# Sparse attention of a vision tower on full tiles of 128 tokens, with probabilities divided before they are turned

## The chip, the cores and the metric

The kernel runs on one core of a Trainium2 chip. The metric is the device time of one execution in microseconds; the times below are medians of several runs on the chip.

## What is computed

Two transformer layers over 64 images of 49 tokens (3136 tokens, 192 columns each): patch embedding, a group attention with a neuron layer (top 4 of 128 neurons), then the sparse attention that is changed here and a mixture of 8 experts. Cut to what the change touches (`_L1_attn_ref`), with 12 heads of 16 columns, on the normalised tokens of each image:

```python
qkv = x @ qkv_w.T + qkv_b                 # (64, 49, 576) -> q, k, v by 12 heads
attn = (q @ k.T) / temperature            # 49 x 49 a head
# per row, scores below the 24th largest (half of the 49) are left out
out = softmax(kept scores) @ v
h = h + out @ proj_w.T + proj_b
```

The kernel finds the 24th largest of each row of 49 by three rounds of the eight largest.

## The kernel before, in words

The program is a chain of stages, each a block in which the five engines run their own instruction lists and meet by semaphores; a stage begins when every engine has ended the one ahead. Bank names are PSUM banks; nearly all data is float32, so a matmul shows as two records in a trace.

**The stage ahead, `combine_restored`.** VectorE first fills the gaps between images in three tiles (`clear_gaps`, L548), then for 5 groups of 5 token tiles sums four parts of each token (L1602) and normalises the rows (L502). TensorE turns the rows (L513), ScalarE lifts them into `m.xt` (L521), and `Projection` makes queries and keys: `project` (L570) does one turn of 8 images as 4 outputs of two matmuls over 392 columns, `take` (L587) lifts each output with its bias into `m.qt` or `m.kt`, where each image has a slot of 64 columns, and copies the rows themselves into such slots (`m.xs`, L583). Turns 5, 6 and 7 are left out here: `LateProjection` does their 12 outputs in the next stage, one after each of the pairs 2 to 13 (L662, L671).

**The changed stage, `sparse_attention`.** The work is tiled by 32 pairs of images: image b of a pair has the partitions 64 b to 64 b + 48 of a tile of 128, so 98 of 128 rows are in use. For each pair:
- GpSimd `blocks` (L1841): keys of each image times a mask by head, 2 images x 2 chunks of 6 heads, into a ring of two pairs.
- TensorE `scores` (L1772): per chunk and image, queries (64 columns) against the 294 columns of the key block, into bank halves; ScalarE lifts them (L1959).
- VectorE `select`: in each of 12 heads the eight largest (L1884), replaced by a low value (L1889), three rounds, then a mask of the scores at or above the last (L1915). In between it makes the shift of the exponential (L1900).
- ScalarE: 12 exponentials, one a head, each with its own shift (L1968).
- GpSimd `keep`: exponentials times mask (L1851).
- TensorE `turn_probs` (6 transposes, L1796), lifted by ScalarE (L1986, L1987); `heads` (L1808) against value blocks that carry a column of ones, so that the sums of the probabilities come out beside the heads; VectorE `scale` takes the reciprocal (L1922) and multiplies (L1929); TensorE turns the heads (L1814) and ScalarE lifts them (L1995).
- TensorE `values` (L1782 for both images in place, L1786 for the two with their halves exchanged), spread by ScalarE (L1980).

TensorE's order is written out in one loop: turn_probs(i-1), turn_heads(i-2), scores(i+1), heads(i-1), values(i), a late step. VectorE does select(i), then scale(i-1); GpSimd blocks(i+2), keep(i); ScalarE lifts probabilities and heads of earlier pairs, then the exponentials, the next scores and the values. The lists of VectorE, GpSimd and ScalarE are loops over two pairs.

The stage behind, `output_projection`, reads the heads from `m.at` (L950).

Of the kernel before, what the change touches and what calls it, by code (L numbers as in the profile page):

```python
# [20 lines left out]
U32 = mybir.dt.uint32  # L21

P = 128
# [25 lines left out]

ROUNDS = 7  # L50
# [484 lines left out]
class Projection:  # L535
# [7 lines left out]
    def __init__(self, p, m, name, w, bias, loaded, lifted, late=()):  # L543
        self.late = late
# [13 lines left out]
    def project(self, pe, g):  # L558
# [4 lines left out]
        for c in self.turns(g):  # L563
            if c in self.late:
                continue
# [8 lines left out]
    def take(self, act, g):  # L574
# [68 lines left out]


class LateProjection:

    TURNS = range((TURNS - 1) * GROUP * P // Projection.N - 1, IMAGES // Projection.PER)  # L650
    STEPS = 4 * len(TURNS)
    FIRST_PAIR = TURNS[0] * Projection.PER // 2

    def __init__(self, p, m, bank):
        self.m, self.bank = m, bank[0:DH, 0:Projection.N]
        self.ready, self.out = [p.sem("late_" + n) for n in ("ready", "out")]

    def product(self, pe, step):

        m, c, o = self.m, self.TURNS[step // 4], step % 4  # L660
        for h in range(2):
# [1885 lines left out]
```

## Time and profile before

| | us |
|---|---|
| runs: median of 3 (lowest to highest) | 1853.04 (1844.19 to 1862.09) |
| the profiled execution | 1846.83 |
| its span, from the first to the last instruction | 1845.1 |
| TensorE busy in the span (matmuls) | 1216.6 |
| VectorE busy | 1046.3 |
| GpSimd busy | 642.8 |
| ScalarE busy | 544.3 |
| mean granted clock of TensorE, as a share of 2.4 GHz | 0.753 |

The times are of whole executions; busy times are unions of the intervals in which an engine had an instruction. Ends of matmuls are modelled. In rows of the trace, PE is TensorE, PEld its loading of weights, DVE VectorE, ACT ScalarE, POOL GpSimd, SP the engine that issues loads.

### The profile page before, as it was taken

To read this page: it belongs to the slowest core of one execution; us is meant where nothing else is said; L and a number is where in the kernel's file an instruction comes from. 1 tells how busy PE (TensorE), PEld (TensorE's weight loads), DVE (VectorE), ACT (ScalarE), POOL (GpSimd) and SP (SyncE) were. 2 spreads that over 40 slices of the span, in tenths; PEclk is the share of its full clock that TensorE was granted. 3 is DMA by queue.
4 is the path that set the end of the run, shared out by engine and by line. 5 is a ranking of instruction groups with operands and counts; after the bars stand their busy time and mean duration, and the time that the engine had idled before them with its cause. 6 is when DMAs were issued, how large, how long until landed. Compare 5 with 4: busy or idle time off the path is not lost. (4 is left out here: it accounts for less than half of the span.)

```text
span 1845.1 us, 30066 instructions
## 1 busy us (share of the span) xinstructions
PE 1216.6 (66%) x7538; PEld 947.3 (51%) x7538; DVE 1046.3 (57%) x5325; ACT 544.3 (29%) x1632; POOL 642.8 (35%) x709
## 2 busy tenths in 40 slices
PE   3949886546467777256767436897667785149990
PEld 3934773336267777245667413554445574026660
DVE  4563555888685333533344296989999854501114
ACT  2614223400122222012222115666656511012220
POOL 1120030000766577257677512434343230220005
PEclk8969988556578988667898757667865575569995
DMA  8000201000224665644465360000000000043313
GB/s 268 2 1 0 70 1 54 0 1 1 73 69 135 177 177 163 206 126 132 122 192 177 103 194 27 1 1 0 1 0 1 1 1 1 26 134 99 102 43 114
DMA packets 119449, 138.17 MB, mean 75 GB/s; under 512 B 19204, under 2 KB 99972, under 8 KB 119332
## 3 DMA queue, kind: packets, MB, share of 16 engines
q1 hardware_dynamic: 98612, 93.59, 17.4%
q0 software_dynamic: 18976, 40.20, 7.2%
q10 hardware_dynamic: 1744, 2.92, 0.5%
q8 instruction: 61, 1.00, 0.2%
q14 instruction: 56, 0.46, 0.1%
HBM read 105.34 MB, written 31.31 MB: 74 GB/s over the span
## 5 line engine op out<-in xcount | busy, mean ns | idle before, releaser
L1426 PE MATMUL bank<-tail,ring 128*96 x900 | 163.2, 320 | 43.4 <-issue 40.1
L1460 DVE COPY arena<-bank 96x256 f32 x225 | 94.7, 421 | 154.1 <-PE bank L1426 137.7
L1387 POOL DMA_INDIRECT ring<-xn_rows,source x98 | 103.3, 1055 | 224.4 <-DVE source L1260 173.9
L1426 PE MATMUL bank<-arena,ring 96*128 x900 | 135.0, 297 | 39.6 <-issue 31.6
L1426 PEld LDWEIGHTS bank<-tail,ring 128*96 128x96 f32 x900 | 131.0, 196 | 50.6 <-issue 46.9
L1884 DVE MAX8 tail<-tail 128x8 f32<-128x49 f32 x1152 | 136.4, 193 | 21.6 <-ACT tail L1959 19.1
L1426 PEld LDWEIGHTS bank<-arena,ring 96*128 96x128 f32 x900 | 125.4, 211 | 43.4 <-issue 43.3
L1889 DVE MATCH_REPLACE8 tail<-tail 128x49 f32<-128x49 f32 x768 | 138.4, 192 | 0.0
L1460 DVE COPY tail<-bank 128x128 f32 x225 | 65.8, 292 | 111.5 <-PE bank L1426 97.8
L1968 ACT ACTIVATE tail<-tail,a_shift,score_scale 128x49 f32<-128x49 f32 x384 | 125.9, 426 | 3.0 <-DVE a_shift L1900 3.0
L1407 PE MATMUL bank<-ident,ring 128*96 128x128 f32 (+1 forms) x294 | 74.4, 326 | 78.6 <-DMA ring<-hidden_rows,source 63.4
L1387 POOL DMA_INDIRECT ring<-hidden_rows,source x98 | 92.5, 944 | 69.2 <-DMA hidden_rows<-arena 39.6
L1479 ACT ACTIVATE ring<-bank 128x128 f32<-128x128 f32 (+1 forms) x196 | 59.5, 304 | 186.0 <-PE bank L1470 156.9
L1851 POOL TENSOR_TENSOR tail<-tail 128x588 f32<-128x588 f32 x32 | 41.6, 1299 | 208.1 <-DVE tail L1915 178.7
L1395 POOL DMA_INDIRECT fk_parts<-ring,target x98 | 95.0, 969 | 43.2 <-ACT ring L1479 22.2
L1291 PE MATMUL bank<-tail 128*128 128x98 f32 x400 | 77.8, 359 | 48.6 <-DVE tail L1253 48.2
L1395 POOL DMA_INDIRECT rk_parts<-ring,target x98 | 95.2, 971 | 37.4 <-issue 21.7
L1291 PEld LDWEIGHTS bank<-tail 128*128 128x128 f32 x400 | 71.1, 267 | 56.0 <-DVE tail L1253 55.8
L1414 ACT ACTIVATE arena<-bank 96x256 f32<-96x256 f32 x98 | 35.2, 378 | 214.3 <-PE bank L1407 214.0
L1796 PE MATMUL bank<-ident,tail 128*128 128x128 f32 x192 | 45.0, 400 | 76.7 <-POOL tail L1851 69.3
L513 PE MATMUL bank<-ident,tail 128*96 128x128 f32 x200 | 37.1, 324 | 85.9 <-DVE tail L502 80.6
L2278 PE MATMUL bank<-arena 96*128 96x512 f32 x192 | 87.8, 612 | 3.3 <-DMA arena<-L_ffn_w 2.0
(289 smaller groups left out, 2717.9 us busy)
## 6 DMA issues: line engine op xcount, KB each, us to landing
ring<-L_ffn_f_know SPq DMA_DIRECT2D x225, 96.0 KB
ring<-L_ffn_r_know SPq DMA_DIRECT2D x225, 96.0 KB
ring<-rk_parts SPq DMA_DIRECT2D x24, 384.0 KB, 3.7
arena<-L_ffn_w SPq DMA_DIRECT2D x16, 576.0 KB, 4.3
arena<-x SPq DMA_DIRECT2D x4, 1920.0 KB, 17.6
moe_in<-zeros SPq DMA_DIRECT2D x1, 3072.0 KB, 12.8
arena<-moe_in SPq DMA_DIRECT2D x8, 384.0 KB
moe_out<-arena POOLq DMA_DIRECT2D x8, 384.0 KB, 5.2
```

The costliest lines, as they stand in the source:

```text
L1291: mm = pe.matmul(m.bank[7][:, P:P + SLOT_TILES], self.row_hot[:, t % 2, k, :], self.tile_hot[:, t % 2, k, :], start=(t == 0 and k == 0), s ...
L1387: pool.indirect_dma_start(out=self.x[:, t % X_RING, :], out_offset=None, in_=self.rows, in_offset=bass.IndirectOffsetOnAxis(ap=self.m.sour ...
L1395: pool.indirect_dma_start(out=self.parts, out_offset=bass.IndirectOffsetOnAxis(ap=self.m.target[:, self.r, t:t + 1], axis=0), in_=self.o[: ...
L1407: mm = pe.transpose(m.bank[t % 2][0:self.kp, h * P:(h + 1) * P], self.x[:, t % X_RING, h * self.kp:(h + 1) * self.kp], m.ident[:, :])
L1426: mm = pe.matmul(m.bank[2 + s % 4][0:self.op, o * WINDOW:(o + 1) * WINDOW], self.w[:, s % W_RING, h, o * self.op:(o + 1) * self.op], self. ...
L1460: dve.tensor_copy(self.product_of[:, :, bass.ds(begins[s % LOADS], WINDOW)], m.bank[2 + s % 4][0:self.op, 0:self.oh * WINDOW].rearrange("q ...
L1479: act.activation(self.o[:, t % O_RING, :], m.bank[6 + t % 2][:, 0:self.n], ACT.Copy).then_inc(self.rows_out, 1)
L1796: mm = pe.transpose(PT[j // 4][:, (j % 4) * P:(j % 4 + 1) * P], kept[i % 2][:, 2 * j:2 * j + 2, :].rearrange("q h k -> q (h k)"), m.ident[ ...
L1884: ins = dve.max(top[:, h, :], x(h))
L1889: ins = dve.match_replace(work[:, h, :], top[:, h, :], x(h), LOWEST)
L1968: ins = act.activation(ex[u][:, h, :], score(u, h), ACT.Exp, bias=shift[:, u, h:h + 1], scale=m.score_scale[:, 0:1])
L2278: mm = pe.matmul(m.bank[2 + f % 2][:, :], w1[:, u, h, f * P:(f + 1) * P], xt[:, u, h, :], start=(h == 0), stop=(h == 1))
```

## The change

Tokens are taken in 25 full tiles of 128 rows, whatever image they belong to; a tile meets three or four images.

- Queries are kept 81 columns apart by image, with 32 zero columns between images, keys without gaps. A tile's scores are made in parts of 32 rows, each on its own quarter of the output partitions: the product of its first image and, where the part crosses into the next image, a second product that is added. Zero columns make the rows of the other image add nothing.
- GpSimd builds key blocks by image into a ring of four, each when the scores that last read its place are done; it also lowers the scores by their row maximum, so that ScalarE does one exponential over all 588 columns; and it multiplies the kept probabilities by the reciprocal of their sums before they are turned.
- VectorE makes these sums and reciprocals for the tile before, between its own rounds; the shift and the scaling of heads go, and so do the column of ones, the turning back of the heads, and the values with exchanged halves. Heads come out of TensorE already transposed, three groups of 32 output partitions per chunk, one set for each image that the tile meets.
- All projection turns are in the stage ahead; the copies of the rows into slots go, and `clear_gaps` fills the gaps of the queries alone.
- Instruction lists of all engines are written out, with no loops.

The core of the diff:

```diff
+QSTRIDE = SEQ + 32
...
     def clear_gaps(self, eng):
 
-        for x in (self.m.qt, self.m.kt, self.m.xs):
-            eng.memset(x[:, :, :].rearrange("q h (i k) -> q h i k", k=SLOT)[:, :, :, SEQ:SLOT], 0.0)
+        eng.memset(self.m.q1[:, :, 0:QSTRIDE - SEQ], 0.0)
+        gaps = self.m.q1[:, :, QSTRIDE - SEQ:].rearrange("q h (i k) -> q h i k", k=QSTRIDE)[:, :, :, SEQ:QSTRIDE]
+        eng.memset(gaps, 0.0)
...
-            if c in self.late:
-                continue
...
-        act.wait_ge(self.lifted, (g + 1) * GROUP)
         for c in self.turns(g):
-            columns = slice((c * self.PER + 1) * SLOT, ((c + 1) * self.PER + 1) * SLOT)
-            by_image = lambda x, h: x[:, h, columns].rearrange("q (i k) -> q i k", k=SLOT)[:, :, 0:SEQ]
-            for h in range(2):
-                act.activation(by_image(m.xs, h), m.xt[:, h, c * self.N:(c + 1) * self.N]
-                               .rearrange("q (i k) -> q i k", k=SEQ), ACT.Copy)
-            for o in range(4) if c not in self.late else ():
+            at = QSTRIDE - SEQ + c * self.PER * QSTRIDE
+            for o in range(4):
                 act.wait_ge(self.ready, 4 * c + o + 1)
-                act.activation(by_image(m.qt if o < 2 else m.kt, o % 2),
-                               m.bank[o][0:DH, 0:self.N].rearrange("q (i k) -> q i k", k=SEQ),
-                               ACT.Identity, bias=self.bias[:, o:o + 1]).then_inc(self.out, 1)
+                if o < 2:
+                    out = m.q1[:, o, at:at + self.PER * QSTRIDE].rearrange("q (i k) -> q i k", k=QSTRIDE)[:, :, 0:SEQ]
+                    got = m.bank[o][0:DH, 0:self.N].rearrange("q (i k) -> q i k", k=SEQ)
+                else:
+                    out, got = m.k1[:, o - 2, c * self.N:(c + 1) * self.N], m.bank[o][0:DH, 0:self.N]
+                act.activation(out, got, ACT.Identity, bias=self.bias[:, o:o + 1]).then_inc(self.out, 1)
...
-class LateProjection:
...
-                        mm = pe.matmul(m.bank[t % GROUP][:, 0:D], m.at[:, h, t * P:(t + 1) * P], w[:, h, :],
+                        mm = pe.matmul(m.bank[t % GROUP][:, 0:D], heads[:, h, t * P:(t + 1) * P], w[:, h, :],
...
-    qk = Projection(p, m, "qk1", m.w_qkv1, m.b_qk1, (m.sems["c_qkv1"], 16), ln.lifted, late=LateProjection.TURNS)
+    qk = Projection(p, m, "qk1", m.w_qkv1, m.b_qk1, (m.sems["c_qkv1"], 16), ln.lifted)
...
+class SparseAttention:
...
+    NH, HB = HEADS, HEADS // 2
+    KEYS = HB * SEQ
+    PART = 32
+    K_RING, V_RING = 4, 7
...
+    def scores(self, pe, t):
+        m, KEYS, PART = self.m, self.KEYS, self.PART
+        pe.wait_ge(self.k_blocks, images_of(t)[-1] + 1)
+        if t >= 2:
+            pe.wait_ge(self.scores_out, t - 1)
+        parts = range(-(-(min(TOKENS, (t + 1) * P) - t * P) // PART))
+        of = [range((t * P + g * PART) // SEQ, min(IMAGES, -(-(t * P + (g + 1) * PART) // SEQ))) for g in parts]
+        for c in range(2):
+            for n in range(2):
+                for g in parts:
+                    if n < len(of[g]):
+                        a = of[g][n]
+                        at = PART + a * QSTRIDE + t * P + g * PART - a * SEQ
+                        mm = pe.matmul(self.S[t % 2][c][g * PART:(g + 1) * PART, 0:KEYS], m.q1[:, c, at:at + PART],
+                                       self.kb[:, a % self.K_RING, c, :], start=(n == 0), stop=(n == len(of[g]) - 1))
+        mm.then_inc(self.scores_ready, 1)
+    def values(self, pe, a):
+        m = self.m
+        if a >= 2:
+            pe.wait_ge(self.v_blocks, a - 1)
+        wv = m.w_qkv1[:, :, 2 * D:3 * D]
+        for c in range(2):
+            for e in range(2):
+                mm = pe.matmul(self.V[a % 2][e * SLOT:(e + 1) * SLOT, 0:D], m.xt[:, c, a * SEQ:a * SEQ + SLOT], wv[:, c, :],
+                               start=(c == 0), stop=(c == 1))
+        mm.then_inc(self.v_ready, 1)
+    def turn_probs(self, pe, t):
+        pe.wait_ge(self.scaled, t + 1)
+        if t:
+            pe.wait_ge(self.heads_out, t)
+        for j in range(self.HB):
+            mm = pe.transpose(self.PT[j // 4][:, (j % 4) * P:(j % 4 + 1) * P],
+                              self.kept[t % 2][:, 2 * j:2 * j + 2, :].rearrange("q h k -> q (h k)"), self.m.ident[:, :])
+        mm.then_inc(self.probs_turned, 1)
+    def heads(self, pe, t):
+        PART = self.PART
+        pe.wait_ge(self.probs_out, t + 1)
+        pe.wait_ge(self.v_blocks, images_of(t)[-1] + 1)
+        for a in images_of(t):
+            lo, hi = max(0, a * SEQ - t * P), min(P, (a + 1) * SEQ - t * P)
+            for c in range(2):
+                for jj in range(3):
+                    mm = pe.matmul(self.O[jj * PART:(jj + 1) * PART, c * P + lo:c * P + hi],
+                                   self.vb[:, a % self.V_RING, 3 * c + jj, :], self.pt[:, 3 * c + jj, lo:hi],
+                                   start=True, stop=True)
+        mm.then_inc(self.heads_ready, 1)
+    def block(self, pool, a):
+        m = self.m
+        if a >= self.K_RING:
+            pool.wait_ge(self.scores_ready, last_tile(a - self.K_RING) + 1)
+        for c in range(2):
+            ins = pool.tensor_tensor(self.kb[:, a % self.K_RING, c, :].rearrange("q (h k) -> q h k", h=self.HB),
+                                     m.k1[:, c, a * SEQ:(a + 1) * SEQ].unsqueeze(1).broadcast_to([DH, self.HB, SEQ]),
+                                     m.head_mask[:, :].unsqueeze(2).broadcast_to([DH, self.HB, SEQ]), ALU.mult)
+        ins.then_inc(self.k_blocks, 1)
...
+    def lower(self, pool, t):
+        pool.wait_ge(self.top1, 2 * t + 2)
+        if t >= 2:
+            pool.wait_ge(self.kept_ready, t - 1)
+        pool.tensor_tensor(self.ex[t % 2], self.sc[t % 2], self.top_a[t % 2][:, :, 0:1].broadcast_to([P, self.NH, SEQ]),
+                           ALU.subtract).then_inc(self.lowered, 1)
+    def keep(self, pool, t):
+        pool.wait_ge(self.exp_ready, t + 1)
+        pool.wait_ge(self.masked, t + 1)
+        if t >= 2:
+            pool.wait_ge(self.probs_turned, t - 1)
+        pool.tensor_tensor(self.kept[t % 2][:, :, 0:SEQ], self.ex[t % 2], self.mask[t % 2], ALU.mult).then_inc(self.kept_ready, 1)
+    def scale(self, pool, t):
+        kept = self.kept[t % 2][:, :, 0:SEQ]
+        pool.wait_ge(self.inverse, t + 1)
+        pool.tensor_tensor(kept, kept, self.total[t % 2].unsqueeze(2).broadcast_to([P, self.NH, SEQ]), ALU.mult)\
+            .then_inc(self.scaled, 1)
+    def select(self, dve, t):
+        u = t % 2
+        half = [range(n * self.HB, (n + 1) * self.HB) for n in range(2)]
+        def largest(top, x, n, done):
+            for h in half[n]:
+                ins = dve.max(top[:, h, :], x[:, h, :])
+            ins.then_inc(done, 1)
+        def without(top, x, n, done):
+            for h in half[n]:
+                ins = dve.match_replace(self.work[:, h, :], top[:, h, :], x[:, h, :], LOWEST)
+            ins.then_inc(done, 1)
+        dve.wait_ge(self.scores_out, t + 1).then_inc(self.passed, 1)
+        if t >= 2:
+            dve.wait_ge(self.lowered, t - 1)
+        for n in range(2):
+            largest(self.top_a[u], self.sc[u], n, self.top1)
+        for n in range(2):
+            dve.wait_ge(self.top1, 2 * t + n + 1).then_inc(self.passed, 1)
+            without(self.top_a[u], self.sc[u], n, self.rest1)
+        for n in range(2):
+            dve.wait_ge(self.rest1, 2 * t + n + 1).then_inc(self.passed, 1)
+            largest(self.top_b, self.work, n, self.top2)
+        for n in range(2):
+            dve.wait_ge(self.top2, 2 * t + n + 1).then_inc(self.passed, 1)
+            without(self.top_b, self.work, n, self.rest2)
+        if t:
+            self.sum(dve, t - 1)
+        for n in range(2):
+            dve.wait_ge(self.rest2, 2 * t + n + 1).then_inc(self.passed, 1)
+            largest(self.top_c, self.work, n, self.top3)
+        if t:
+            self.invert(dve, t - 1)
+        dve.wait_ge(self.top3, 2 * t + 2)
+        if t >= 2:
+            dve.wait_ge(self.kept_ready, t - 1)
+        dve.tensor_tensor(self.mask[u], self.sc[u], self.top_c[:, :, 7:8].broadcast_to([P, self.NH, SEQ]), ALU.is_ge)\
+            .then_inc(self.masked, 1)
+    def sum(self, dve, t):
+        dve.wait_ge(self.kept_ready, t + 1)
+        if t >= 2:
+            dve.wait_ge(self.scaled, t - 1)
+        dve.reduce_sum(self.total[t % 2], self.kept[t % 2][:, :, 0:SEQ], AX.X).then_inc(self.summed, 1)
+    def invert(self, dve, t):
+        dve.wait_ge(self.summed, t + 1)
+        dve.reciprocal(self.total[t % 2], self.total[t % 2]).then_inc(self.inverse, 1)
...
+    def lift_scores(self, act, t):
+        act.wait_ge(self.scores_ready, t + 1)
+        if t >= 2:
+            act.wait_ge(self.masked, t - 1)
+            act.wait_ge(self.lowered, t - 1)
+        for c in range(2):
+            ins = act.activation(self.sc[t % 2][:, c * self.HB:(c + 1) * self.HB, :],
+                                 self.S[t % 2][c][:, 0:self.KEYS].rearrange("q (h k) -> q h k", h=self.HB), ACT.Copy)
+        ins.then_inc(self.scores_out, 1)
+    def exps(self, act, t):
+        act.wait_ge(self.lowered, t + 1)
+        act.activation(self.ex[t % 2], self.ex[t % 2], ACT.Exp, scale=self.m.score_scale[:, 0:1]).then_inc(self.exp_ready, 1)
...
+            attend.scores(pe, 0)
+            for t in range(TILES + 1):
+                if t + 1 < TILES:
+                    attend.scores(pe, t + 1)
+                if t < TILES:
+                    for a in new[t]:
+                        attend.values(pe, a)
+                if t:
+                    attend.turn_probs(pe, t - 1)
+                    attend.heads(pe, t - 1)
+        @block.gpsimd
+        def _(pool):
+            for a in new[0]:
+                attend.block(pool, a)
+            attend.clear(pool)
+            for t in range(TILES + 1):
+                if t + 1 < TILES:
+                    for a in new[t + 1]:
+                        attend.block(pool, a)
+                if t < TILES:
+                    attend.lower(pool, t)
+                if t:
+                    attend.scale(pool, t - 1)
+                if t < TILES:
+                    attend.keep(pool, t)
```

## Rows read from the trace of the kernel before

**Rows 1.** The page's part 1: engine, busy us, share, instructions.

```profile
PE 1216.6 (66%) x7538; PEld 947.3 (51%) x7538; DVE 1046.3 (57%) x5325; ACT 544.3 (29%) x1632; POOL 642.8 (35%) x709
```

**Rows 2.** Windows: length, then busy PE, PEld, DVE, ACT, POOL, clock, DMA, GB/s.

```profile
1108.40:1135.70 27.30, 22.90 (x85) 11.40 (x83) 17.62 (x60) 16.68 (x38) 3.09 (x4) 1.00 0.12 36
1137.60:1476.80 339.20, 256.44 (x1712) 166.94 (x1712) 317.80 (x2848) 209.11 (x719) 124.75 (x162) 0.65 0.00 1
...
1388.50:1476.80 88.30, 69.63 (x442) 48.43 (x442) 80.70 (x719) 51.53 (x180) 27.02 (x33) 0.50 0.00 1
```

**Rows 3.** Waits of the stage: who for whom, total us, times, longest.

```profile
POOL tail L1851 <- DVE tail L1915: 178.7, 28, 8.5
...
DVE tail L1884 <- ACT tail L1959: 19.1, 5, 15.8
```

**Rows 4.** Timeline of VectorE, one pair, L1889 left out: start, us, instruction.

```profile
1418.37 0.77 DVE L1915 TENSOR_TENSOR tail<-tail 128x588 bf16<-128x588 f32 x1
1419.06 0.23 DVE L1922 RECIPROCAL tail<-bank 128x12 f32<-128x12 f32 x1
...
1419.93 1.43 DVE L1884 MAX8 tail<-tail 128x8 f32<-128x49 f32 x12 [0.20 <-issue]
...
1422.35 0.21 DVE L1900 TENSOR_SCALAR a_shift<-tail,score_scale 128x12 f32<-128x12 f32 x1
...
1428.48 0.77 DVE L1915 TENSOR_TENSOR tail<-tail 128x588 bf16<-128x588 f32 x1
```

**Rows 5.** Groups by line: busy, mean ns, idle before (sum, reciprocal, masking, key blocks).

```profile
L856 DVE TENSOR_REDUCE a_total<-arena 128x8 f32<-128x392 f32 x8 | 4.4, 552 | 0.0
...
L858 DVE RECIPROCAL a_inverse<-a_total 128x8 f32<-128x8 f32 x8 | 1.6, 203 | 0.3
...
L1851 POOL TENSOR_TENSOR tail<-tail 128x588 f32<-128x588 f32 x32 | 41.6, 1299 | 208.1 <-DVE tail L1915 178.7 <-ACT tail L1968 29.4
```

**Rows 6.** Timeline of TensorE, one pair at clock 0.50.

```profile
1420.66 1.54 PE L1796 MATMUL bank<-ident,tail 128*128 128x128 f32 x6 [1.67 <-POOL tail L1851]
...
1422.56 2.23 PE L1772 MATMUL bank<-ring,arena 96*64 96x294 f32 x8
1424.58 1.45 PE L1808 MATMUL bank<-a_vb,ring 128*64 128x34 f32 x24
1425.95 1.65 PE L1782 MATMUL bank<-ring,arena 96*128 96x192 f32 x4
1427.53 1.55 PE L1786 MATMUL bank<-ring,arena 96*64 96x192 f32 x8
```

**Rows 7.** Timelines of ScalarE and GpSimd in the same pair.

```profile
1422.73 0.38 ACT L1987 ACTIVATE ring<-bank 128x256 f32<-128x256 f32 x1
```

```profile
1420.56 2.60 POOL L1841 TENSOR_TENSOR ring<-arena,head_mask 96x294 f32<-96x294 f32 x4
```

**Rows 8.** Timeline of TensorE, one pair at clock 1.00.

```profile
1184.76 0.85 PE L1796 MATMUL bank<-ident,tail 128*128 128x128 f32 x6 [0.90 <-ACT arena L671]
...
1185.76 1.21 PE L1772 MATMUL bank<-ring,arena 96*64 96x294 f32 x8
1187.02 0.89 PE L1808 MATMUL bank<-a_vb,ring 128*64 128x34 f32 x24
...
1188.69 0.88 PE L1786 MATMUL bank<-ring,arena 96*64 96x192 f32 x8
```

**Rows 9.** Timeline of TensorE in group attention: four quarters of the array.

```profile
191.41 0.45 PE L775 MATMUL bank<-arena 49*64 49x49 f32 x16 [0.47 <-ACT arena L911]
```

**Rows 10.** Timeline, start of the stage.

```profile
1137.57 5.15 POOL L1841 TENSOR_TENSOR ring<-arena,head_mask 96x294 f32<-96x294 f32 x8 [11.55 <-SPq L1758]
...
1143.36 1.43 DVE L1884 MAX8 tail<-tail 128x8 f32<-128x49 f32 x12 [15.76 <-ACT tail L1959]
```

**Rows 11.** Timeline, the stage ahead: its first fills, its last turn and copies.

```profile
1059.64 1.71 DVE L551 MEMSET arena<- 96x1980 f32 x1 [19.95 <-PEq L1506]
...
1065.41 8.42 DVE L1602 SCALAR_TENSOR_TENSOR h<-ring,w,h 128x192 f32<-128x192 f32 x20
```

```profile
1126.83 5.51 PE L570 MATMUL bank<-tail,ring 96*96 96x392 f32 x16 [0.47 <-ACT tail L521]
...
1132.18 0.82 PE L513 MATMUL bank<-ident,tail 128*96 128x128 f32 x6
...
1135.33 1.80 ACT L583 ACTIVATE arena<-tail 96x392 f32<-96x392 f32 x4
```

**Rows 12.** Timelines: VectorE beside GpSimd, in two other stages.

```profile
1076.21 8.55 DVE L1602 SCALAR_TENSOR_TENSOR h<-ring,w,h 128x192 f32<-128x192 f32 x20
1076.27 0.47 POOL L209 TENSOR_SCALAR rstd<-mv 128x5 f32<-128x5 f32 x1 [27.57 <-DVE mv L229]
```

```profile
1486.39 2.07 DVE L229 COPY mv<-mv_group 128x10 f32<-128x10 f32 x1
```

More of the change, by code:

```diff
@@ L541, with __init__ @@
     N = PER * SEQ
-    def __init__(self, p, m, name, w, bias, loaded, lifted, late=()):
-        self.late = late
+    def __init__(self, p, m, name, w, bias, loaded, lifted):
         self.m, self.w, self.bias, self.loaded, self.lifted = m, w, bias, loaded, lifted
@@ L642, in take @@
                                    ACT.Identity, bias=m.b_qk0[:, o:o + 1], scale=SCALE).then_inc(self.out, 1)
-class LateProjection:
[L650 to L661, printed above, removed]
-            mm = pe.matmul(self.bank, m.w_qkv1[:, h, o * DH:(o + 1) * DH],
-                           m.xt[:, h, c * Projection.N:(c + 1) * Projection.N], start=(h == 0), stop=(h == 1))
-        mm.then_inc(self.ready, 1)
-    def take(self, act, turn, o):
-        m = self.m
-        at = o * COLS + (self.TURNS[turn] * Projection.PER + 1) * SLOT
-        act.wait_ge(self.ready, o + (4 * turn + 1))
-        act.activation(m.qk[:, bass.ds(at, Projection.PER * SLOT)].rearrange("q (i k) -> q i k", k=SLOT)[:, :, 0:SEQ],
-                       self.bank.rearrange("q (i k) -> q i k", k=SEQ),
-                       ACT.Identity, bias=m.b_qk1[:, bass.ds(o, 1)]).then_inc(self.out, 1)
-def pair_columns(x, h, i):
-    return x[:, h, (2 * i + 1) * SLOT:(2 * i + 3) * SLOT]
 def group_attention(nc, p, m):
@@ L931, in _, with output_projection @@
                 lift_heads(STEPS - 1)
[L934 removed]
+def output_projection(nc, p, m, name, heads, w, r_bias, w_next=None):
     ready, with_bias, added, part, aggregated, stats, passed = [p.sem(f"{name}_{n}") for n in (
@@ new lines, in area, with _ @@
+        return m.tail[:, at[0] - n:at[0]]
+    attend = SparseAttention(p, m, area, m.tail[:, TILES * D + 2 * PADDED:SLOT_COLS])
+    new = [[a for a in images_of(t) if first_tile(a) == t] for t in range(TILES)]
+    with nc.Block() as block:
+        @block.tensor
+        def _(pe):
+            attend.scores(pe, 0)
[23 more added lines that the diff above has]
+                    attend.keep(pool, t)
+        @block.vector
+        def _(dve):
+            for t in range(TILES):
+                attend.select(dve, t)
+            attend.sum(dve, TILES - 1)
+            attend.invert(dve, TILES - 1)
+        @block.scalar
+        def _(act):
+            attend.set_values(act)
+            attend.lift_scores(act, 0)
+            for t in range(TILES + 1):
+                if t < TILES:
+                    attend.exps(act, t)
+                    if t + 1 < TILES:
+                        attend.lift_scores(act, t + 1)
+                    for a in new[t]:
+                        attend.spread_values(act, a)
+                if t:
+                    attend.lift_probs(act, t - 1)
+                    attend.lift_heads(act, t - 1)
@@ L2419, in build @@
         m.n_attn0 = 0
-        m.qt, m.kt, m.xs = [m.arena[0:DH, i * 2 * COLS:(i + 1) * 2 * COLS].rearrange("q (h n) -> q h n", h=2)
-                            for i in range(3)]
-        m.qk = m.arena[0:DH, 0:4 * COLS]
+        n = QSTRIDE - SEQ + IMAGES * QSTRIDE
+        m.q1 = m.arena[0:DH, 0:2 * n].rearrange("q (h n) -> q h n", h=2)
+        m.k1 = m.arena[0:DH, 2 * n:2 * n + 2 * TOKENS].rearrange("q (h n) -> q h n", h=2)
+        n = 2 * n + 2 * TOKENS
+        m.at1 = m.arena[0:DH, n:n + 2 * PADDED].rearrange("q (h n) -> q h n", h=2)
+        n += 2 * PADDED
+        m.values = m.arena[:, n:n + 7 * HEADS * HEAD]
         m.at = m.xt
@@ L2489, in build @@
         p.stage(group_attention, m)
-        p.stage(output_projection, m, "proj0", m.w_proj0, m.r_bproj0)
+        p.stage(output_projection, m, "proj0", m.at, m.w_proj0, m.r_bproj0)
         p.stage(route, m)
@@ L2494, in build @@
         p.stage(sparse_attention, m)
-        p.stage(output_projection, m, "proj1", m.w_proj1, m.r_bproj1, m.w_switch)
+        p.stage(output_projection, m, "proj1", m.at1, m.w_proj1, m.r_bproj1, m.w_switch)
         p.stage(route_experts, m)
```

331 lines of the change are left out of this document (66 added, 265 removed).

## Prediction

> **What bounds the kernel now.** I read the page first [rows 1]: no engine is busy for more than 66% of the span, so the whole-span shares decide nothing and the stage that changes is read by itself. Its window [rows 2] holds 339.20 us, and there VectorE is busy for 317.80 of them, TensorE for 256.44, ScalarE for 209.11 and GpSimd for 124.75. The waits of the stage say the same [rows 3]: GpSimd idles 178.7 us for VectorE's mask, while VectorE waited for scores 19.1 us in all, of which 15.8 us is the one wait before its first instruction. So the period of a pair is VectorE's own work. Two masks in the timeline [rows 4] lie 1428.48 - 1418.37 = 10.11 us apart. 32 such pairs, a head and a tail make the 339.2 us.
>
> TensorE is next, and how near it is depends on its clock. The stage's granted clock is 0.65 [rows 2], between the two levels (1.2 and 2.4 GHz), so about 70% of it went by at 1.2 GHz; from 1388 us to the end it was 0.50 throughout, with TensorE busy 69.63 of 88.30 us. It did not rise although the engine idled only some 1.7 us in a pair.
>
> **VectorE per tile.** The change does 25 tiles of 128 rows in place of 32 pairs of 98 rows. The maxima, replacements and the mask are the same instructions at the same shape, so a tile costs a pair less what goes and plus what comes [rows 4, 5]. Going: reciprocal and scaling from PSUM, 1419.93 - 1419.06 = 0.87; the shift, 0.21. Coming: a sum of 128x588 and a reciprocal. No row shows that sum; the nearest is 392 elements in 552 ns, so it lies between 0.55 and 588/392 x 552 = 0.83, and I take 0.75, nearer the upper end since its size is what grows. The reciprocal is 0.20 (8 elements). 10.11 - 1.08 + 0.95 = 9.98, say 10.0 us.
>
> **GpSimd per tile.** Key blocks are unchanged in number (64 images x 2 x 0.65; four of them take 2.60 [rows 7]), 3.3 us a tile; lowering, masking and scaling are three passes over 588 elements at 1.30 [rows 5], 3.9. Together 7.2 of 10: not the bound, but it now works beside VectorE's mask (below). Its order is blocks, lower, scale, keep: scale waits for the reciprocal, and keep is queued behind it; scale can start at about 9.3 of a tile, keep at 10.6, blocks for the tile after next then end at 5.9 of the next tile, the scores 2 to 4 us later, their copy 0.8 after that. VectorE wants them at 10.0: they fit at the high clock and miss by about 0.7 at the low one when a tile brings three new images. ScalarE's twelve exponentials become one of 588 elements; the stage has it idle 130 of 339 us, and I count nothing for it.
>
> **TensorE per tile, from steps.** Pairs of matmuls on two column halves start within nanoseconds of each other and share a step. At the low clock [rows 6]: the scores, 8 records in 4 steps, run from 1422.56 to 1424.58, 0.505 a step; heads, 24 records in 12 steps, to 1425.95, 0.114 a step; the half-width values, 4 steps, 1.55. New work:
> - Scores: 32-row parts on four column groups. An image boundary falls into 62 of the 98 parts, so in nearly every tile some group has two products; 2 chunks x 2 products x 2 records = 8 steps, if four groups run at once: 4.0 us.
> - Values: one image now takes the 4 steps of a pair's, 2.56 images a tile, some 1.4 each: 3.6.
> - Heads: 88 image pieces in 25 tiles, 3.5 a tile, 2 chunks x 2 records each with three groups at once: 14 steps x 0.114 = 1.6.
> - Turning: transposes start at 1420.66 and the second copy ends at 1423.11 [rows 6, 7]; 2.5 with the semaphore, and nothing lies between now, since the scores that covered this copy are issued ahead of it.
> Sum 11.7 us at the low clock. At the high clock [rows 8] scores take 1.26 for 4 steps, so 2.5; values 0.8 x 2.56 = 2.0; heads 14 x 0.07 = 1.0; turning 0.85 + 0.9 + 0.1 = 1.9: 7.4. So at 2.4 GHz VectorE sets the tile with 10.0, at 1.2 GHz TensorE with 11.7. That is the largest unknown here: all high gives 10.0, all low 11.7. I take 60% at the low clock, a little less than before as TensorE has fewer pauses: 11.0.
>
> Four groups at once are seen once, two by two: 16 records of 49 columns in 0.45 us [rows 9], four starting together. Four side by side no row shows; bounds are the 8 steps and two at a time (below).
>
> The Trainium skill, "TensorE: Matmul & The Clock Gate", Part 3 on packing small matmuls, gives 2.38 for three column tiles, not 3. By it scores and heads would be about a quarter dearer (an estimate), 13.1 at the low clock; the row with four in 0.45 us speaks for nearly full gain.
>
> **Head and tail.** Before, blocks start at 1137.57 and the first maximum at 1143.36: 5.8 [rows 10]. Two more blocks (1.3) and four more steps (2.0) make 9.1, the first tile without sum and reciprocal 9.0: mask at 18. After the last mask: keep 1.3, sum and reciprocal 0.95, scale 1.3, turning 2.5, heads and copy 1.2, waits 0.8: 8. So the stage is 18 + 24 x 11.0 + 8 = 290, against 339.2: -49. The late projection steps that ran among the pairs are in the 339.2, so their removal is counted.
>
> **The stage ahead.** Three projection turns (24 matmuls of 392 columns) move from the pairs into it and nothing hides them, as they come after the last rows: a turn takes from 1126.83 to 1132.18, 5.35 at the high clock [rows 11]. Turns 4 and 5 end at 1137.5; the last transposes and copies take 2.2 without the 0.94 copy among them; turns 6 and 7 end at 1150.4, the last copy out at 1151.1, against 1137.1 before (1135.33 + 1.80): +14.0. At the low clock it would be up to twice 16: +16 more; 1108 to 1135 us had the clock at 1.00 [rows 2], so I take the high one. Ahead of that, VectorE clears gaps: three fills end at 1065.41, 5.8 after 1059.64, now about 4096/1980 x 1.71 + 0.5 = 4.0; VectorE is never idle from there to its last rows, so -1.7. Net +12.3.
>
> **Sum.** 1846.83 (the profiled execution; 1845.1 of span and 1.7 around it) - 49 + 12.3 = 1810. The runs' median is 6.2 us above the profiled execution, so 1816. Loops are written out for VectorE, ScalarE and GpSimd too; TensorE runs written out already at 104 records in 10 us without a wait for code in the stage's list, so I count nothing. The projection behind reads its rows from another tile, at no cost.
>
> **Rivals.**
> - *Two column groups at a time* (the slower side). TensorE, in the stage's scores and heads: 12.8 score products give 12.8 x 0.505 = 6.5 in place of 4.0, heads 6 steps an image, 2.4 in place of 1.6. The tile is 15.0 at the low clock, 9.0 at the high. It decides from a mean tile of 12.5 us, where 26 + 24 x 12.5 = 326 plus 12.3 equals what is there. All low: 26 + 360 + 12 - 339 = +59, 1912 on the medians; with 60% low (13.0) +11, 1864. For: no row with four beside each other; against: the four of rows 9 and perfect pairs.
> - *Mask against scale on shared ports.* GpSimd's scale now starts with VectorE's mask; before, GpSimd idled there. A VectorE copy of 10 elements took 2.07 us while GpSimd worked on 960-element rows, and a GpSimd step of 5 elements 0.47 beside VectorE's two-input sums [rows 12]. If the mask waits out the scale, a tile is 11.3 for VectorE: mix 11.5, -37 + 12 = -25, 1828. Against: the sums beside that step ran on at 8.55 for 20, against 8.42 for the group ahead [rows 11, 12].
>  The Trainium skill, "GPSIMD Engine Reference", section 1, names this contention for VectorE instructions with two SBUF inputs, which the mask is; by it the rival is 1828, and the two rows show its direction, not its size.
> - *Low clock throughout*, in the moved turns too: 26 + 24 x 11.7 - 339 = -32, + 12 + 16 = -4: 1849, no change.
>
> **Chances.** Forecast 0.62, two groups 0.12 (slower for most of it), shared ports 0.13, low clock 0.13 (half of it faster, as only the stage may be low). A measurement of this kernel tells about 1%, 18.5 us, from no change. Faster 0.62 + 0.13 + 0.06 = 0.81; slower 0.08; the same 0.11. Range: low end all high clock, 26 + 240 - 339 + 12 = -61, 1792, less 4 for the sum at its lower bound: 1788; high end the low clock throughout with a little of two groups, 1856, which leaves out most of the first rival.
>
> **What would show it.** Right: masks 10 us apart where the clock is 1.00, 11 to 12 where it is 0.50; four score records starting together; the stage ahead ending about 12 us later with 128 projection records in it in place of 80; VectorE idle only for scores. Wrong: score steps of two; the mask over 1 us; masks 13 us apart; VectorE waiting for keep.

## The result, and the profile after

The changed kernel takes 1810.61 us (median of 4 runs, 1804.61 to 1815.18), the kernel before 1850.12 in the same comparison: the ratio is 0.975, with a 95% interval of 0.971 to 0.979. It is faster, and 5 us below the 1816 forecast. The profiled execution took 1807.26 us, with 1805.5 of span, 39.6 less than the profiled one of before (1846.83).

The total hides three differences of unlike kind, which the windows by stage take apart. First the changed kernel: routing, which the change doesn't touch, then the stage ahead, then the attention stage (columns as in [rows 2]).

```profile
292.40:386.50 94.10, 59.37 (x182) 32.76 (x182) 59.32 (x405) 35.42 (x159) 0.00 (x0) 0.52 0.08 26
1074.00:1164.10 90.10, 57.43 (x178) 28.12 (x178) 60.99 (x182) 26.77 (x57) 7.97 (x10) 0.77 0.38 115
1164.40:1441.00 276.60, 214.84 (x2358) 122.75 (x2358) 245.71 (x2175) 100.55 (x279) 183.09 (x206) 0.65 0.01 2
```

Routing in the kernel before:

```profile
292.90:376.90 84.00, 49.05 (x182) 28.61 (x182) 59.30 (x405) 35.32 (x159) 0.00 (x0) 0.62 0.09 30
```

The attention stage went from the 339.4 us between its first and last instruction to 276.6 (-62.8; its window in [rows 2] is the same to 0.2 us); the stage ahead, from its first fill [rows 11] to its last copy, from 77.5 to 90.1 (+12.6). That would be -50.2. The other 10.6 us were given back, on balance, in stages with the same code (the rest of them differ by up to 6 us either way and nearly cancel): routing alone has the same 182 matmuls, 405 VectorE and 159 ScalarE instructions, as long on VectorE to 0.02 us, yet takes 10.1 us more, since its matmuls ran at a mean clock of 0.52 and not 0.62.

Inside the attention stage, the groups that answer to [rows 5], and the waits that answer to [rows 3] (VectorE's first wait, 33.1, reaches back into the stage ahead):

```profile
L1868 DVE TENSOR_TENSOR tail<-tail 128x588 bf16<-128x588 f32 x25 | 19.0, 761 | 0.0
L1876 DVE TENSOR_REDUCE tail<-tail 128x12 f32<-128x588 f32 x25 | 18.9, 754 | 2.3 <-POOL tail L1814 2.3
L1880 DVE RECIPROCAL tail<-tail 128x12 f32<-128x12 f32 x25 | 5.2, 209 | 0.0
...
L1822 POOL TENSOR_TENSOR tail<-tail 128x588 f32<-128x588 f32 x25 | 40.5, 1622 | 79.2 <-DVE tail L1880 79.2
L1814 POOL TENSOR_TENSOR tail<-tail 128x588 f32<-128x588 f32 x25 | 32.5, 1298 | 6.5 <-DVE tail L1868 6.5
```

```profile
DVE tail L1836 <- ACT tail L1898: 46.9, 15, 33.1
...
PE bank L1742 <- POOL ring L1789: 25.1, 14, 5.0
```

L1868 is the mask, L1876 and L1880 the row sum and its reciprocal, L1822 GpSimd's division, L1814 its masking ("keeping"), L1789 the key blocks, L1836 the maxima, L1898 ScalarE's copy of the scores, L1742 the scores. The 25 masks start from 1182.01 to 1431.43 us, 10.39 apart in the mean (forecast 11.0). They come in two kinds: some 15 tiles of 9.75 to 10.05, and nine of 10.4 to 11.7. VectorE waited 46.9 - 33.1 = 13.8 us for scores, nearly all in those nine. One of the longer ones, on three engines; VectorE first, then GpSimd, then TensorE:

```profile
1315.31 0.77 DVE L1868 TENSOR_TENSOR tail<-tail 128x588 bf16<-128x588 f32 x1
1317.54 1.43 DVE L1836 MAX8 tail<-tail 128x8 f32<-128x49 f32 x12 [1.47 <-ACT tail L1898]
...
1324.50 0.75 DVE L1876 TENSOR_REDUCE tail<-tail 128x12 f32<-128x588 f32 x1
1325.17 1.41 DVE L1836 MAX8 tail<-tail 128x8 f32<-128x49 f32 x12
1326.51 0.20 DVE L1880 RECIPROCAL tail<-tail 128x12 f32<-128x12 f32 x1
1326.63 0.76 DVE L1868 TENSOR_TENSOR tail<-tail 128x588 bf16<-128x588 f32 x1
```

```profile
1305.71 1.64 POOL L1822 TENSOR_TENSOR tail<-tail 128x588 f32<-128x588 f32 x1 [2.17 <-DVE tail L1880]
1307.31 1.30 POOL L1814 TENSOR_TENSOR tail<-tail 128x588 f32<-128x588 f32 x1
1308.57 3.87 POOL L1789 TENSOR_TENSOR ring<-arena,head_mask 96x294 f32<-96x294 f32 x6
```

```profile
1302.44 2.19 PE L1742 MATMUL bank<-ring,arena 96*32 96x294 f32 x28 [0.47 <-POOL ring L1789]
1304.56 1.52 PE L1754 MATMUL bank<-ring,tail 96*64 96x192 f32 x16
1307.41 0.87 PE L1763 MATMUL bank<-ident,tail 128*128 128x128 f32 x6 [1.32 <-POOL tail L1822]
1309.24 1.01 PE L1776 MATMUL bank<-ring,arena 128*32 128x13 f32 x48 [0.96 <-ACT ring L1920]
1312.50 4.11 PE L1742 MATMUL bank<-ring,arena 96*32 96x294 f32 x28 [2.25 <-POOL ring L1789]
```

Read it along the hand-overs. GpSimd divides from 1305.71, keeps from 1307.31, builds the blocks of three new images until 1312.44; the scores start 0.06 us later and take 4.11 at the low clock; ScalarE's copy ends at 1317.39 and VectorE goes on at 1317.54, having been free since 1316.07. TensorE stood idle 2.25 us before these scores. The same 28 score records took 2.19 us one tile earlier at the high clock, and there was no gap.

### The profile page after: what moved, and what is told of

It is laid out like the page before. It is cut to its first block and busy times, and to the rows that moved or that the text cites. A ratio compares the mean times of both kernels' runs of the same rounds, so it can differ in the third digit from the quotient of the medians.

```text
span 1805.5 us, 29845 instructions
## 1 busy us (share of the span) xinstructions
PE 1202.3 (67%) x8232; PEld 913.2 (51%) x8232; DVE 971.1 (54%) x4651; ACT 434.7 (24%) x1188; POOL 701.2 (39%) x753
## 5 line engine op out<-in xcount | busy, mean ns | idle before, releaser
L1388 PE MATMUL bank<-tail,ring 128*96 x900 | 158.7, 313 | 43.4 <-issue 40.6
L1388 PE MATMUL bank<-arena,ring 96*128 x900 | 144.7, 311 | 35.4 <-issue 32.3
L1388 PEld LDWEIGHTS bank<-arena,ring 96*128 96x128 f32 x900 | 134.6, 225 | 38.8 <-issue 38.7
L1388 PEld LDWEIGHTS bank<-tail,ring 128*96 128x96 f32 x900 | 126.5, 191 | 50.6 <-issue 46.4
L1836 DVE MAX8 tail<-tail 128x8 f32<-128x49 f32 x900 | 106.7, 194 | 46.9 <-ACT tail L1898 46.9
L1357 POOL DMA_INDIRECT rk_parts<-ring,target x98 | 95.2, 971 | 37.1 <-issue 18.6
L1742 PE MATMUL bank<-ring,arena 96*32 96x294 f32 x640 | 92.7, 629 | 25.2 <-POOL ring L1789 25.1
L1841 DVE MATCH_REPLACE8 tail<-tail 128x49 f32<-128x49 f32 x600 | 107.8, 193 | 0.0
L211 POOL TENSOR_SCALAR rstd<-mv 128x5 f32<-128x5 f32 x30 | 7.8, 260 | 221.3 <-DVE mv L231 178.1
L1789 POOL TENSOR_TENSOR ring<-arena,head_mask 96x294 f32<-96x294 f32 x128 | 82.8, 676 | 28.1 <-SPq L1945 25.6
L1369 PEld LDWEIGHTS bank<-ident,ring 128*96 128x96 f32 (+1 forms) x294 | 42.5, 154 | 96.4 <-issue 49.6
```

Source lines behind the costliest of these rows:

```text
L1357: pool.indirect_dma_start(out=self.parts, out_offset=bass.IndirectOffsetOnAxis(ap=self.m.target[:, self.r, t:t + 1], axis=0), in_=self.o[: ...
L1369: mm = pe.transpose(m.bank[t % 2][0:self.kp, h * P:(h + 1) * P], self.x[:, t % X_RING, h * self.kp:(h + 1) * self.kp], m.ident[:, :])
L1388: mm = pe.matmul(m.bank[2 + s % 4][0:self.op, o * WINDOW:(o + 1) * WINDOW], self.w[:, s % W_RING, h, o * self.op:(o + 1) * self.op], self. ...
L1742: mm = pe.matmul(self.S[t % 2][c][g * PART:(g + 1) * PART, 0:KEYS], m.q1[:, c, at:at + PART], self.kb[:, a % self.K_RING, c, :], start=(n ...
L1789: ins = pool.tensor_tensor(self.kb[:, a % self.K_RING, c, :].rearrange("q (h k) -> q h k", h=self.HB), m.k1[:, c, a * SEQ:(a + 1) * SEQ].u ...
L1836: ins = dve.max(top[:, h, :], x[:, h, :])
```

## Experiments

Theory A, formed from these rows: the lost 13.8 us are GpSimd's chain (division, keeping, three blocks), with a low-clock score behind it. Theory B, the forecast's own: TensorE has too much to do in a tile at the low clock. Edits are to the changed kernel.

**The changed kernel again.**

> The changed kernel as it is, a second time. Theory: the stages that the change doesn't touch moved only by the granted clock of their matmuls (routing 94 us at a clock of 0.52 against 84 at 0.62 in the kernel before), so here routing takes anything from 84 to 95 us, in step with its clock, while the attention stage stays at 277 us (272 to 281) with 11 to 15 us of VectorE waiting for lifted scores, and the stage ahead of it at 90. Rival: the ten microseconds in routing are the change's own doing; then routing is at 94 again at whatever clock.

1808.7 us (1802.11 to 1811.19). The kernel before took 1862.79 in this comparison (7 runs) and not 1850.12, so the ratio is 0.970 (0.962 to 0.977); the next three experiments were compared with the same runs. Routing, attention:

```profile
303.10:388.90 85.80, 51.11 (x182) 29.75 (x182) 59.29 (x405) 35.31 (x159) 0.00 (x0) 0.60 0.09 29
...
1168.40:1445.40 277.00, 206.54 (x2358) 118.61 (x2358) 245.68 (x2175) 100.19 (x279) 183.07 (x206) 0.68 0.01 2
```

The same code does routing in 85.8 us at a clock of 0.60: the ten microseconds were the clock's. This time the group attention took some of them instead, 76.3 us for 68.9. All profiles here have routing at 84 to 86 or at 94 us. Attention took 277.0 us, with 14.2 of waiting; in the two experiments below that leave it alone it took 276.1 and 275.8. The stage ahead took 93.1, just outside what I expected, with the clock low behind its last rows. So single executions differ by some ten microseconds through the clock alone, and edits inside a stage are judged below by its own length.

**Key blocks two tiles ahead.**

```diff
-    K_RING, V_RING = 4, 7
+    K_RING, V_RING = 7, 7
...
+            for a in new[1]:
+                attend.block(pool, a)
             for t in range(TILES + 1):
-                if t + 1 < TILES:
-                    for a in new[t + 1]:
-                        attend.block(pool, a)
                 if t < TILES:
                     attend.lower(pool, t)
+                if t + 2 < TILES:
+                    for a in new[t + 2]:
+                        attend.block(pool, a)
                 if t:
                     attend.scale(pool, t - 1)
```

The seven slots are laid anew (not shown in the diff), in columns that nothing else uses in this stage.

> Seven key block slots in place of four, and GpSimd builds the blocks two tiles ahead, right after a tile's scores were lowered, so that they stand neither behind the division nor behind the keeping. Theory A (VectorE's 13 us of waiting are set by GpSimd's chain: division beside the mask, keeping, three blocks, then scores): the waiting falls to 3 us or less and the stage from 277 to about 266. Theory B (TensorE's own order sets it at the low clock: scores stand behind the turning and the head products of an earlier tile, which end about 6.0 us after a mask; 6.0 + 4.15 for the scores + 0.72 for the lift is 10.9, and a tile of VectorE is 9.77): only what the blocks lag behind the head products goes, 1 to 2.4 us in some five tiles; waiting 6 to 9 us, stage about 271.

1792.33 us (1785.34 to 1799.17); ratio to the kernel before (1862.79) 0.961 (0.953 to 0.968). Its window, VectorE's waits and TensorE's (the maxima are now L1839, the copy L1901, scores L1745, blocks L1792, turning L1766, division L1825):

```profile
1165.20:1429.40 264.20, 186.31 (x2358) 111.74 (x2358) 244.75 (x2175) 98.49 (x279) 183.24 (x206) 0.74 0.01 2
```

```profile
DVE tail L1839 <- ACT tail L1901: 35.4, 4, 33.1
...
PE bank L1766 <- POOL tail L1825: 43.8, 16, 7.1
...
PE bank L1745 <- POOL ring L1792: 5.0, 1, 5.0
```

Theory A: the waiting fell from 13.8 to 2.3 us and the stage to 264.2, with masks 9.87 apart. Scores wait for blocks once, at the start, and not 14 times; what TensorE idles for now is the division (43.8 us in 16 tiles), while VectorE hardly waits. The fear in theory B, scores behind late heads, showed in three tiles by 0.8 us each. The clock was higher too, 0.74 against 0.65, so the next run matters.

**Scores a tile earlier as well.** On top of the edit above:

```diff
             attend.scores(pe, 0)
+            attend.scores(pe, 1)
             for t in range(TILES + 1):
-                if t + 1 < TILES:
-                    attend.scores(pe, t + 1)
                 if t < TILES:
                     for a in new[t]:
                         attend.values(pe, a)
+                if t + 2 < TILES:
+                    attend.scores(pe, t + 2)
                 if t:
                     attend.turn_probs(pe, t - 1)
```

> As the seven slots with blocks two tiles ahead, and TensorE also makes its scores a tile earlier: the values of tile t, the scores of tile t+2, and only then the turning and the heads of tile t-1. Theories A and B both: VectorE waits for lifted scores less than 2 us in all, the masks stand 9.8 apart throughout, stage 262 to 266 us, kernel about 1798. If the waits of the kernel with blocks ahead alone are as many as in the changed kernel and go here, TensorE's order was the cause; if they are gone there already, GpSimd's chain. Rival C: the waiting moves to the kept probabilities (the row sums wait for GpSimd, which now builds blocks before it divides and keeps); then the gap stands ahead of the reduce, and the stage stays at 272 or more.

```profile
1156.60:1420.20 263.60, 204.41 (x2358) 119.30 (x2358) 244.57 (x2175) 93.46 (x279) 183.16 (x206) 0.69 0.01 2
```

Masks 9.86 apart, 2.2 us of waiting, all in two neighbouring tiles. The stage is as long as with the blocks alone, at a clock of 0.69, where the changed kernel run again had 0.68 and waited 14.2 us. The two tiles stand in the last third of a stretch that was at the low clock throughout:

```profile
1212.20:1266.70 54.50, 49.68 (x474) 28.84 (x466) 52.33 (x463) 17.95 (x54) 40.03 (x44) 0.50 0.01 2
```

The longest such stretch in the changed kernel's stage is shorter, 37.4 us (1238.0 to 1275.4). So with the blocks out of the way and the scores a tile earlier, 54.5 us at 1.2 GHz cost VectorE 2.2 us; what a longer stretch would cost is not shown. Rival C fell: nothing moved to the row sums. The kernel's time, 1802.79 us (1790.16 to 1814.4), says less than the stage, as the other stages' clocks spread it.

**The reciprocal right behind the sums.**

```diff
         if t:
             self.sum(dve, t - 1)
+            self.invert(dve, t - 1)
         for n in range(2):
             dve.wait_ge(self.rest2, 2 * t + n + 1).then_inc(self.passed, 1)
             largest(self.top_c, self.work, n, self.top3)
-        if t:
-            self.invert(dve, t - 1)
```

> The reciprocal of the row sums moves right behind the sums, ahead of the third round of maxima, so that GpSimd divides beside MAX8 and not beside the mask. Theory: the division takes 1.18 us in place of 1.64 and is over before the mask; keeping starts 0.15 us after the mask in place of 1.00; blocks, turning and heads come 0.85 us earlier, so the stalls of 1.5 us shrink to 0.6 or go, at a price of 0.1 us a tile for the reciprocal that now stands right behind its input; waiting 3 to 6 us, stage 268 to 273. Rival: GpSimd's two-input product slows beside any VectorE instruction; then it stays at 1.64 or MAX8 gets longer, keeping still starts 0.15 after the mask, and half of that is lost again.

1799.19 us (1795.16 to 1800.49), ratio 0.965 (0.958 to 0.972); stage 272.8. GpSimd and VectorE in one tile (mask L1867, reciprocal L1879):

```profile
1350.69 1.18 POOL L1822 TENSOR_TENSOR tail<-tail 128x588 f32<-128x588 f32 x1 [3.30 <-DVE tail L1879]
1352.87 1.31 POOL L1814 TENSOR_TENSOR tail<-tail 128x588 f32<-128x588 f32 x1 [1.00 <-issue]
```

```profile
1349.58 0.76 DVE L1875 TENSOR_REDUCE tail<-tail 128x12 f32<-128x588 f32 x1
1350.38 0.23 DVE L1879 RECIPROCAL tail<-tail 128x12 f32<-128x12 f32 x1
1350.53 1.41 DVE L1836 MAX8 tail<-tail 128x8 f32<-128x49 f32 x12
1351.97 0.77 DVE L1867 TENSOR_TENSOR tail<-tail 128x588 bf16<-128x588 f32 x1
```

The division takes 1.18 us beside the maxima and 1.64 beside the mask; it now ends before the mask, and keeping starts 0.13 us behind the mask's end in place of 1.00. Waiting falls to 5.7 us: the stalls of 1.5 us shrink to between 0.3 and 0.6, and two of 1.35 and 1.19 stay, in tiles of two new images whose blocks had been done for 2.6 to 2.7 us before the scores began. But a tile without a stall grows from 9.76 to 10.01, more than the 0.1 expected: the reciprocal now waits for the sum it reads (1349.58 to 1350.53 is 0.95, where the sum alone took 0.67), while in its old place it had filled the wait of the mask for the last maxima. The theory stands, at 24 x 0.25 = 6 us of price, so that the stage gains only 3.8.

**Without the division.** The sums, reciprocals and GpSimd's product are left out, so the heads are of undivided probabilities.

```diff
-        pe.wait_ge(self.scaled, t + 1)
+        pe.wait_ge(self.kept_ready, t + 1)
...
-            self.sum(dve, t - 1)
...
-            self.invert(dve, t - 1)
...
-                    attend.scale(pool, t - 1)
...
-            attend.sum(dve, TILES - 1)
-            attend.invert(dve, TILES - 1)
```

> Left out of the changed kernel: the division of the probabilities by their row sums (the sums and the reciprocal on VectorE, the product on GpSimd); the heads are of undivided probabilities. Theory (VectorE sets the tile, GpSimd's chain its stalls): the tile without a stall falls from 9.76 to 8.8 us (less 0.754 and 0.209), keeping starts 0.15 us after the mask in place of 1.00, and since chain and tile shrink by about the same 0.9 us, some stalls of 1.5 us stay: stage 277 - 24 x 0.96 - about 3 behind the last mask = 251 (247 to 256). Rival (TensorE sets the pace of the low-clock stretches): the masks stay 10 or more apart there, stage 262 or more.

```profile
DVE tail L1836 <- ACT tail L1894: 49.6, 11, 37.1
```

VectorE's last maxima and the mask (L1864) in a tile:

```profile
1399.51 1.42 DVE L1836 MAX8 tail<-tail 128x8 f32<-128x49 f32 x12
1400.97 0.77 DVE L1864 TENSOR_TENSOR tail<-tail 128x588 bf16<-128x588 f32 x1
```

The kernel took 1784.46 us (one run). The stage took 255.9 us, at the upper edge of the expectation. Stalls stayed as expected (49.6 - 37.1 = 12.5 us). The tile without a stall fell to 9.09 us, 0.67 less and not 0.96: the row sum is what the division costs VectorE in a tile, the reciprocal nothing. From the start of the last maxima to the mask it is 1.46 us here without a reciprocal and 1.46 in the changed kernel with one (1325.17 to 1326.63). Part by part, dividing as rows costs 24 x 0.67 = 16 us and 3.3 behind the last mask.

**Three projection turns twice over.**

```diff
-                for h in range(2):
+                for h in (0, 1, 0, 1) if c >= 5 else (0, 1):
```

> The matmuls of the last three of the eight projection turns in the stage ahead are done twice over (the same sums, begun anew), 24 more products of 392 columns. Theory: nothing hides the projection at the end of that stage, so it grows by about 16 us (three turns of 5.35 us), 90 to 106, and a turn taken into that stage costs its full time. Rival: a part of it stands under the ScalarE evictions or the layer norm of the last group; then under 8 us.

TensorE at the end of that stage, first of the changed kernel, then with the doubled turns:

```profile
1139.77 10.77 PE L570 MATMUL bank<-tail,ring 96*96 96x392 f32 x32 [0.47 <-ACT tail L523]
...
1152.72 10.77 PE L570 MATMUL bank<-tail,ring 96*96 96x392 f32 x32 [0.47 <-ACT tail L523]
```

```profile
1138.53 16.04 PE L570 MATMUL bank<-tail,ring 96*96 96x392 f32 x48 [0.47 <-ACT tail L523]
...
1156.74 21.31 PE L570 MATMUL bank<-tail,ring 96*96 96x392 f32 x64 [0.47 <-ACT tail L523]
```

The stage took 105.9 us, 15.8 more: nothing hides a turn there. The kernel took 1828.0 us (one run).

**The gaps' zeros on GpSimd.** The call moves from VectorE's list to GpSimd's:

```diff
-            qk.clear_gaps(dve)
+            qk.clear_gaps(pool)
```

> The zeros in the gaps of the queries are written by GpSimd, which is idle there, and not by VectorE ahead of its first weighted sum. Theory: the sum of the first tile waits for its load anyway, which lands 3 to 4 us after the stage begins, so 0 to 1 us is saved of the 90. Rival: the fill of 3.5 us is all on the path; then the stage falls to 86 or 87.

VectorE's first weighted sums:

```profile
1088.41 8.55 DVE L1564 SCALAR_TENSOR_TENSOR h<-ring,w,h 128x192 f32<-128x192 f32 x20 [23.72 <-DMA ring<-rk_parts]
```

They now wait for their load, and start 13.5 us after the stage before ends, in place of 14.8: 1.3 saved, a little over the 0 to 1 expected. The stage as a whole did not get shorter than 90.1 (92.4), since here too the last projections began at the low clock. In the kernel without the division, whose stage ahead has the zeros on VectorE, the clock of this stage rose and fell in the same places; there it took 94.1 us, and from the first weighted sum to the last copy 89.8, here 89.9. So the 1.3 us at the front are kept, though the kernel's time (1821.68 us, one run) can't show them.

**Blocks ahead and the gaps on GpSimd together.**

> Seven key block slots with blocks two tiles ahead, and the gaps' zeros on GpSimd: the two edits of the changed kernel that cost nothing elsewhere. Attention stage 264 (262 to 267), the stage ahead 87 to 90, kernel 1785 to 1800 by where the clock of the untouched stages falls.

1793.93 us (median of 6, 1788.08 to 1806.93), ratio 0.966 (0.961 to 0.970) to the kernel before, which took 1858.61 in this comparison (11 runs); attention 262.4 us with 0.8 of waiting, the stage ahead 91.7 us, longer than expected, by its clock. In the kernel's time the second edit added nothing that can be told apart. The two kernels with blocks ahead and scores where they were stand some 16 us below the changed kernel (1810.61 and 1808.7). Run beside it, the slowest with blocks ahead (1799.17) lies under its fastest (1802.11). The one with scores a tile earlier, whose attention stage is as short, is only 6 to 8 us below in its median (1802.79), and its runs overlap with the changed kernel's.

## Why the prediction was right, and where it was not

*VectorE's tile.* Forecast 9.98 from the pair less 1.08 plus 0.95; 9.76 without a stall. The instructions were right (sum 0.754 for 0.75, reciprocal 0.209 for 0.20). That they would add their whole length was wrong: leaving both out saved 0.67 us a tile and not 0.95, as the reciprocal filled a wait and cost nothing. 24 tiles, counted at 10.0, make this 6 us.

*The mean tile of 11.0.* This step failed. It took 60% of tiles to be TensorE's, at 11.7, and 40% VectorE's, at 10.0. TensorE's steps were right: 4.11 for eight score steps counted as 4.0, 2.19 counted as 2.5. So, nearly, was its sum. In the longest stretch at the low clock, the first score of one tile and of the next lie 11.40 us apart where 11.7 was forecast, and TensorE came late although GpSimd's blocks were done at 1269.61:

```profile
1260.18 0.70 PE L1742 MATMUL bank<-ring,arena 96*32 96x294 f32 x1
...
1271.58 0.70 PE L1742 MATMUL bank<-ring,arena 96*32 96x294 f32 x1
```

```profile
1267.01 2.60 POOL L1789 TENSOR_TENSOR ring<-arena,head_mask 96x294 f32<-96x294 f32 x4
```

The share of time at the low clock was 70% (0.65), as before the change, and not the 60% taken. But TensorE did not set every tile at the low clock, and some tiles at the high one were long. Three windows from mask to mask:

```profile
1285.74:1295.49 9.75, 8.53 (x88) 4.41 (x84) 9.75 (x88) 3.01 (x8) 6.59 (x7) 0.50 0.00 1
1315.31:1326.63 11.32, 9.31 (x123) 5.28 (x117) 9.85 (x88) 6.42 (x20) 6.60 (x7) 0.95 0.01 2
1263.99:1274.40 10.41, 9.45 (x89) 5.79 (x88) 9.85 (x88) 4.12 (x12) 6.60 (x7) 0.50 0.01 2
```

The first, wholly at 1.2 GHz, held VectorE up not at all, and the scores made in it held up the next tile by 0.19 us. The second, nearly all at 2.4 GHz, has the stall of 1.47 us shown above, for scores that ran at 1.2 GHz just ahead of it. In the third TensorE was late, as forecast, by 0.56 us.

So a tile's own clock does not decide. Of the nine long tiles, five waited 1.45 to 1.51 us each (7.4 in all) as in the hand-over followed above: scores that began within 0.06 us of the end of three new images' blocks, and ran at the low clock. In three (0.56, 1.49 and 1.82 us) the blocks had been done for 0.8 to 3.3 us, and TensorE was late by itself; the ninth (1.62) has some of both. The prediction had the blocks' chain in its step on GpSimd, with a miss of 0.7 us for three new images at the low clock; it measures 1.5. Then it dropped that chain and averaged TensorE's sum instead, tile by tile, as though a lag at the low clock could not be made good at the high one. By its own figures and the 70%, TensorE alone would do a tile every 1 / (0.7 / 11.7 + 0.3 / 7.4) = 10.0 us (an estimate), no slower than the 10.0 given to VectorE. Waiting came to 13.8 us in place of the 24 that a mean of 11.0 over 10.0 implies. How much of the three tiles' 3.9 us would have come without late blocks stays open: with the blocks ahead the clock was higher, and with the scores ahead the order was another.

*Why 1.5 and not 0.7.* It put the end of the blocks at 5.9 us of the next tile and the copied scores at 10.7. Here the blocks end at 1312.44, 6.2 after that tile's first maximum (1306.23), since the division beside the mask took 1.64 us in place of 1.30; scores, copy and their hand-overs took 5.1 in place of 4.8, and VectorE was ready 0.2 sooner than at 10.0. The three make 0.8. The ports rival was thus half right: GpSimd's division and VectorE's mask do get in each other's way, but the mask ran at 761 ns and GpSimd paid. The Trainium skill, "GPSIMD Engine Reference", section 1, names the contention; that it falls on GpSimd here is shown by 1.64 against 1.18 us. The last division of the stage, beside which VectorE idles, took 1.18 us too:

```profile
1435.63 1.18 POOL L1822 TENSOR_TENSOR tail<-tail 128x588 f32<-128x588 f32 x1 [1.14 <-DVE tail L1880]
```

*Four groups at once.* Right. The 28 score records of a tile are eight steps of four or three, 0.27 us each at the high clock; two at a time would have taken at least 14 steps. The first step:

```profile
1302.44 0.46 PE L1742 MATMUL bank<-ring,arena 96*32 96x294 f32 x4 [0.47 <-POOL ring L1789]
```

The loss estimated from the Trainium skill's 2.38 for three column tiles ("TensorE: Matmul & The Clock Gate", Part 3) did not show with four: the eight steps forecast at 4.0 us took 4.11, not a quarter more. The price of the rival, two at a time, has a slip: by its own steps its tile at the high clock is 9.4 us and not 9.0, below VectorE's 10.0 either way.

*Head and tail.* Forecast 18 and 8 us, measured 18.4 and 8.8; in the tail, the last sum waited 2.3 us for keeping, which stood behind the division of the tile before.

*The stage ahead.* Forecast +12.3, measured +12.6; the doubled turns show that each costs its 5.3 us in full. The high clock that the forecast took there held in four of the six executions with this stage unedited (90.1 us each); in the two where it fell behind the last rows the stage took 93.1 and 94.1.

*The sum.* Stage 276.6 against 290 (13 us better: 6 from the tile, 9 from what comes on top of it, 15 in place of 24 with the 13.8 of waiting in it, less 1 at the ends) and untouched stages 10.6 us worse by their clock. The two nearly cancel; the hit on the total is closer than the working deserved.

## What to carry to other kernels

When one engine sets the period and another feeds it, don't average the two tile by tile: follow the hand-overs of one tile through every queue, with the slow value of each, and ask how long the buffer is. Ask also whether a lag can be made good before the buffer is empty. Here three more slots for key blocks, and their place ahead of the division, took out 11.5 of 13.8 us of waiting. A short instruction can be free where its engine would wait for its own last result anyway, and cost more than its length if put right behind its input. Where untouched stages move by ten microseconds with the clock, judge an edit by its stage.

## What the runs showed of the hardware

- GpSimd's product of two 588-column operands took 1.64 us beside VectorE's mask (two fp32 inputs) and 1.18 beside MAX8 or an idle VectorE; the mask took 0.75 to 0.77 either way.
- The same code in routing took 84 to 86 or 94 us, at a granted clock of about 0.6 or 0.52, and group attention 69 or 76 to 83 us, in different executions of like kernels.
- Four products side by side on column groups of 32 took a step together: 28 records in eight steps, 2.19 us at the high clock and 4.11 at the low, 0.51 a step, where two side by side took 0.505 in the kernel before.
